# Routing weights of the experts spread by DMA instead of a matmul, and the second layer's tails of two expert pairs issued together

### What is the reference?

```python
flat = _rmsnorm(x, ln2_w).reshape(-1, Cx)                  # 784 tokens an image, 64 features
probs = jax.nn.softmax(flat @ router_w.T, axis=-1)         # 8 experts
tp, ti = jax.lax.top_k(probs, TOPK)                        # 2 of them
tp = tp / (jnp.sum(tp, axis=-1, keepdims=True) + 1e-09)
weights = jnp.sum(tp[..., None] * jax.nn.one_hot(ti, NE, dtype=flat.dtype), axis=1)
out = jnp.zeros_like(flat)
for e in range(NE):
    hh = jax.nn.silu(flat @ w1[e].T) * (flat @ w3[e].T)    # 170 hidden features
    out = out + weights[:, e:e + 1] * (hh @ w2[e].T)
return x + out.reshape(Bx, Tx, Cx)
```

### What does the change do?

The matmul that spread a pair's weights over its rows, its selection matrix, ScalarE's copy of it and the split of the weights into a high and a low part are gone. The eight rows of weights of an image, in SBUF on partitions 0 to 7, are instead copied by eight DMAs, each one row of 784 floats to 64 partitions, into the buffer that held the attention's exponentials. The second layer uses bank 6 for even pairs and bank 7 for odd ones. The tails of an odd pair now lie with their rows exchanged, so that the four tail products of two pairs use the four combinations of row half and column half, and they are issued together after the mains of the odd pair. The last two steps of the second image keep their tails by pairs. VectorE weighs the even pair after these tails, and the odd one a block later. `hh` has four buffers in place of two.

```diff
+            sp.wait_ge(S["pv_ps"], 11 * OWN)
+            for i in range(OWN):
+                sp.wait_ge(S["wts_saved"], 2 * i + 2)
+                for e in range(NE):
+                    at = 64 * (e % 2)
+                    sp.dma_start(bw[i][at:at + 64, e // 2, :], wts[i][e:e + 1, :].unsqueeze(1).broadcast_to([1, 64, TOK])).then_inc(S[f"bw_in{i}"], 16)
...
-        bw = sb("bw", [128, 2, 448])
+        bw = [pt[:, i, :, :] for i in range(OWN)]
-        hh = sb("hh", [128, 2, 3, 448])
+        hh = sb("hh", [128, 4, 3, 448])
...
-                def down(g):
-
-                    c, p = g // 4, g % 4
-                    w = width(c)
-                    if g >= 1:
-                        pe.wait_ge(S["bw_saved"], 8 * j + g)
-                    else:
-                        pe.wait_ge(S["wts_ready"], 2 * j + 2)
+                def mains(g):
+
+                    c, p, G = g // 4, g % 4, 8 * j + g
+                    if G >= 2:
+                        pe.wait_ge(S["z_ready"], G - 1)
+                    elif G == 0:
                         pe.wait_ge(S["den_log"], 2 * OWN)
-                    mm(P[:, 7, 0:w], selp[:, p, :], wts[j][:, tok_cols(c)], start=True,
-                       stop=True).then_inc(S["bw_ps"], 1)
-
-                    pe.wait_ge(S["hh_ready"], 24 * j + 3 * g + 3)
-                    if g >= 1:
-                        pe.wait_ge(S["z_ready"], 8 * j + g)
-                    elif not j:
-                        pe.wait_ge(S["den_log"], 2 * OWN)
-                    for e in range(2):
-                        mm(P[64 * e:64 * e + 64, 6, 0:w], w2[:, 3 * p + e, :], hh[:, g % 2, e, 0:w], start=True,
-                           stop=False)
-                    for e in range(2):
-                        last = mm(P[64 * e:64 * e + 64, 6, 0:w], w2[64 * e:64 * e + TAIL, 3 * p + 2, :],
-                                  hh[64 * e:64 * e + TAIL, g % 2, 2, 0:w], start=False, stop=True)
-                    last.then_inc(S["y_ps"], 1)
+                    pe.wait_ge(S["hh_ready"], 3 * G + 2)
+                    for e in range(2):
+                        mm(P[64 * e:64 * e + 64, 6 + p % 2, 0:width(c)], w2[:, 3 * p + e, :], hh[:, G % 4, e, 0:width(c)],
+                           start=True, stop=False)
+
+                def tails(pairs):
+
+                    for g in pairs:
+                        c, p, G = g // 4, g % 4, 8 * j + g
+                        pe.wait_ge(S["hh_ready"], 3 * G + 3)
+                    for g in pairs:
+                        c, p, G = g // 4, g % 4, 8 * j + g
+                        for e in range(2):
+                            r = tail_row(p, e)
+                            last = mm(P[64 * e:64 * e + 64, 6 + p % 2, 0:width(c)], w2[r:r + TAIL, 3 * p + 2, :],
+                                      hh[r:r + TAIL, G % 4, 2, 0:width(c)], start=False, stop=True)
+                        last.then_inc(S["y_ps"], 1)
 
                 for n in range(26):
                     if n < 24:
                         up(n)
                     if n % 3 == 1 and n > 1:
-                        down(n // 3 - 1)
+                        g = n // 3 - 1
+                        mains(g)
+                        if 8 * j + g >= 14:
+                            tails((g,))
+                        elif g % 2:
+                            tails((g - 1, g))
                     yield
...
-                        act.wait_ge(S["bw_ps"], 8 * j + g + 1)
-                        if g >= 2:
-                            act.wait_ge(S["z_ready"], 8 * j + g - 1)
-                        copy(bw[:, g % 2, 0:w], P[:, 7, 0:w]).then_inc(S["bw_saved"], 1)
...
-                link(V.tensor_tensor(wt[:, :, 0:NE], rs(1), over_tiles(st2[:, 6, :], NE), ALU.mult))
-                V.tensor_copy(wt[:, :, 32:40], wt[:, :, 0:NE]).then_inc(S["wt_ready"], 1)
+                V.tensor_tensor(wt[:], rs(1), over_tiles(st2[:, 6, :], NE), ALU.mult).then_inc(S["wt_ready"], 1)
...
-                low_parts(wts[i], wth, C_LOW32, SPREAD_BANK[i], "wth_ready", "wts_ready", i)
...
+                def weighted(g):
+
+                    c, p, G = g // 4, g % 4, 8 * j + g
+                    w, cols = width(c), tok_cols(c)
+
+                    dve.wait_ge(S["y_ps"], G + 1)
+                    if g == 0:
+                        dve.wait_ge(S[f"bw_in{j}"], 16 * NE)
+                    if G >= 2:
+                        dve.wait_ge(S["z_added"], G - 1)
+                    V.tensor_tensor(zz[:, g % 2, 0:w], bw[j][:, p, cols], P[:, 6 + p % 2, 0:w],
+                                    ALU.mult).then_inc(S["z_ready"], 1)
...
+                    after_tails, one_later = n // 3 - 1, n // 3 - 2
                     if n % 3 == 2 and n > 2:
-                        g = n // 3 - 1
...
+                        if 8 * j + after_tails >= 14:
+                            weighted(after_tails)
+                        elif after_tails % 2:
+                            weighted(after_tails - 1)
+                    if n % 3 == 0 and n > 6 and one_later % 2 and 8 * j + one_later < 14:
+                        weighted(one_later)
...
+def tail_row(p, e):
+
+    return 64 * ((p + e) % 2)
```

More of the change, by code:

```diff
@@ L88 @@
 C_SELL = C_SELH + 3 * 128
-C_PAIR = C_SELL + 3 * 128
-C_DEN = C_PAIR + PAIRS * 128
+C_DEN = C_SELL + 3 * 128
 C_FOLD = C_DEN + 128
 C_LOW64 = C_FOLD + 64
-C_LOW32 = C_LOW64 + 1
-C_MAXROW = C_LOW32 + 1
+C_MAXROW = C_LOW64 + 1
 C_RANK = C_MAXROW + NH
@@ L114, in shape_constants @@
             c[src, (C_SELL if low else C_SELH) + out * 128 + r] = 1
[L115 to L119, removed]
     for r in range(128):
@@ L123, in shape_constants @@
     c[64:, C_LOW64] = -1
-    c[32:64, C_LOW32] = -1
     for h in range(NH):
@@ L174, in vit_block @@
         sel = sb("sel", [128, 6, 128], F32R)
-        selp = sb("selp", [40, PAIRS, 128], F32R)
         idb = sb("idb", [TP, TP], BF16)
@@ L222, in vit_block @@
         mx2 = each("mx2", [TP, NT - 4, NH])
-        wts = each("wts", [40, TOK], F32R)
+        wts = each("wts", [NE, TOK])
         rt = sb("rt", [TP, 8, NT, NE])
-        wt = sb("wt", [TP, NT, 40])
+        wt = sb("wt", [TP, NT, NE])
         first_room = ExitStack()
@@ L264, in vit_block @@
         xmh = sb("xmh", [128, TOK], F32R)
-        wth = xmh[0:40, :]
         early_room = ExitStack()
@@ L446, in vit_block @@
             "wt_ps": "PE: the same turned to rows",
-            "wth_ready": "ACT: their high part",
-            "wts_ready": "DVE: high | low parts",
+            "wts_saved": "ACT: a chunk of those rows in SBUF",
+            **{f"bw_in{i}": f"sync: one expert's row of image {i} on its 64 partitions" for i in range(OWN)},
             "h1_ps": "PE: w1 products of a block",
@@ L453, in vit_block @@
             "hh_ready": "DVE: silu times w3 products",
-            "bw_ps": "PE: a pair's routing weights on its rows",
-            "bw_saved": "ACT: the same in SBUF",
             "y_ps": "PE: w2 products of a pair",
@@ L509, in vit_block @@
         block = ctx.enter_context(nc.Block())
-        D_AFTER, D_ROUTER = 2, 23
+        D_AFTER, D_ROUTER = 2, 22
         SPLIT = [(rraw[:], wr[:, 0:NB], wr[:, NB:], 1)]
@@ L555, in _ @@
                               (own[D:, :], 1.0)]
-            settings = [(ln_bias[:, 0:1], EPS_RMS * EPS_LN), (ln_bias[:, 1:2], EPS_LN), (xs_rows[0][:, :, 0:1], 1.0), (xs_rows[1][:, :, 0:1], 1.0), (wt[:], 0.0)]
+            settings = [(ln_bias[:, 0:1], EPS_RMS * EPS_LN), (ln_bias[:, 1:2], EPS_LN), (xs_rows[0][:, :, 0:1], 1.0), (xs_rows[1][:, :, 0:1], 1.0)]
             for i in range(OWN):
@@ L1081, in after @@
                 pe.wait_ge(S["yn_ready"], 2 * i + 2)
-                if i:
-                    pe.wait_ge(S["wts_ready"], 2)
                 tiled(b, lambda t: yn[:, t * TP:(t + 1) * TP], wo[:], S["wo_ps"])
@@ L1106, in spread @@
                 pe.wait_ge(S["wt_ready"], i + 1)
-                transposes(lambda t: wt[:, t, :], 40, SPREAD_BANK[i], S["wt_ps"])
+                transposes(lambda t: wt[:, t, :], NE, SPREAD_BANK[i], S["wt_ps"])
                 yield
@@ L1128, in up @@
                             if not j:
-                                pe.wait_ge(S["wts_ready"], 2)
+                                pe.wait_ge(S["wts_saved"], 2)
                             else:
@@ L1178, in finish @@
                     else:
-                        pe.wait_ge(S["wts_ready"], 2 * OWN)
+                        pe.wait_ge(S["wts_saved"], 2 * OWN)
                     for t in range(t0, t1):
@@ L1430, in route @@
                 if i:
-                    act.wait_ge(S["wts_ready"], 2 * i)
+                    act.wait_ge(S["xm_ready"], 2 * i)
                 evacuate(xmh, 128, AFTER_BANK[i], "xd2_ps", "xmh_ready", i, 2, 1)
@@ L1440, in spread @@
             def spread(i):
-                evacuate(wth, 40, SPREAD_BANK[i], "wt_ps", "wth_ready", i, 2, 1)
+                evacuate(wts[i], NE, SPREAD_BANK[i], "wt_ps", "wts_saved", i, 2, 1)
                 yield
```

(28 more changed lines are left out.)

### Where does the old version spend its time?

The page is one execution under the profiler, slowest core; times in us unless marked ns, Lnnn a source line. Parts: engine busy times, 40 slices in busy tenths (PEclk is TensorE's granted clock), DMA queues, the critical chain, the costliest instruction groups (busy, mean ns, idle before and its releaser), DMA issues.

```text
span 343.2 us, 8984 instructions; the slowest of 8 cores (339.6 to 343.2 us)
## 1 busy us (share of the span) xinstructions
PE 294.3 (86%) x3828; PEld 181.7 (53%) x3828; DVE 215.3 (63%) x449; ACT 188.4 (55%) x361; POOL 43.7 (13%) x66
## 2 busy tenths in 40 slices
PE   2987679999989996776899699969887997999996
PEld 1241246676666765223776456645445654566563
DVE  2246757888888875457589627754556667645552
ACT  1599758776677752265353234558566473534441
POOL 8001100000000000320020001112320311211211
PEclk9999889999999999698559659999999998999999
DMA  7997000000000000000000000000000000010000
GB/s 177 316 241 160 1 3 4 4 4 4 6 2 5 6 3 4 0 2 0 1 0 2 0 0 2 0 2 0 1 3 1 2 0 0 2 23 0 1 15 11
DMA packets 4376, 8.63 MB, mean 25 GB/s; under 512 B 2512, under 2 KB 3152, under 8 KB 4208
## 3 DMA queue, kind: packets, MB, share of 16 engines
q1 hardware_dynamic: 4336, 8.05, 9.3%
HBM read 7.65 MB, written 0.40 MB: 23 GB/s over the span
## 4 chain that ended last, share of the span: by engine, by line
PE 64%; DVE 18%; ACT 9%; issue 5%; DMA 2%; POOL 1%; SPq 0%; DVEq 0%; ACTq 0%
PE P L1134 10%; PE P L777 7%; PE P L721 6%; PE P L996 5%; PE P L764 5%; PE P L715 4%; PE P L1156 4%; PE P L1159 4%; PE P L1038 3%; DVE mx L1732 3%; PE P L1051 3%; DVE dz_rows L1591 3%; DMA x1f<-in_patches 2%; DVE dsum L1554 2%; PE P L700 2%
## 5 line engine op out<-in xcount | busy, mean ns | idle before, releaser
L1458 ACT ACTIVATE su<-P 128x448 f32<-128x448 f32 (+3 forms) x48 | 23.8, 497 | 37.0 <-PE P L1134 34.7
L1732 DVE TENSOR_REDUCE mx<-P 112x1 f32<-112x336 f32 (+5 forms) x80 | 34.5, 480 | 12.4 <-PE P L999 8.3
L1134 PE MATMUL P<-xm,wmh 128*128 128x448 f32 (+3 forms) x96 | 35.8, 376 | 3.6 <-ACT su L1458 1.8
L1405 ACT ACTIVATE pt<-P 112x672 f32<-112x672 f32 (+3 forms) x44 | 26.0, 642 | 20.6 <-PE P L1038 20.2
L1845 DVE TENSOR_TENSOR hh<-su,P 128x448 f32<-128x448 f32 (+3 forms) x48 | 26.4, 561 | 11.7 <-ACT su L1458 10.7
L1134 PE MATMUL P<-xm,wml 128*128 128x448 f32 (+3 forms) x96 | 32.7, 343 | 0.0
L996 PE MATMUL P<-kx,qx 128*112 128x336 f32 (+4 forms) x80 | 30.2, 437 | 2.8 <-DVE mx L1732 1.4
L1212 ACT ACTIVATE si<-P,fraw 128x512 f32<-128x512 f32 (+1 forms) x26 | 17.4, 669 | 21.8 <-PE P L715 21.8
L777 PEld LDWEIGHTS P<-dz_rows,xs_rows 64*64 64x64 f32 x784 | 21.3, 133 | 10.4 <-DVE dz_rows L1591 10.4
L1134 PEld LDWEIGHTS P<-xm,wmh 128*128 128x128 f32 (+1 forms) x96 | 17.7, 185 | 16.4 <-issue 9.8
L777 PE MATMUL P<-dz_rows,xs_rows 64*64 64x128 f32 x784 | 24.4, 272 | 1.0 <-DVE dz_rows L1591 1.0
(11 more groups left out here) (234 smaller groups left out, 652.2 us busy)
## 6 DMA issues: line engine op xcount, KB each, us to landing
x1f<-in_patches SPq DMA_DIRECT2D x2, 768.0 KB, 11.3
mraw<-in_w SPq DMA_DIRECT2D x2, 724.0 KB, 17.8
x1f<-in_patches SPq DMA_DIRECT2D x1, 832.0 KB, 13.4
con<-in_con SPq DMA_DIRECT2D x1, 823.0 KB, 15.8
rope<-in_rope SPq DMA_DIRECT2D x1, 588.0 KB, 15.8
x1f<-in_patches SPq DMA_DIRECT2D x1, 512.0 KB, 8.4
own<-in_own SPq DMA_DIRECT2D x1, 392.0 KB, 9.6
w<-in_w SPq DMA_DIRECT2D x1, 384.0 KB, 18.3
```

What stands on the lines that cost most here:

```text
L1134: last = mm(P[0:m, b + n % 2, 0:width(c)], w[:, o:o + m], xm[j][:, tok_cols(c)], start=(w is wmh), stop=(w is wml))
L1405: nc.scalar.activation(pt[0:TP, kb % 2, 2 * hp:2 * hp + 2, q0:q1], P[0:TP, b:b + 2, unread:unread + q1 - q0], ACT.Exp, scale=float(HD) ** ...
L1458: nc.scalar.activation(su[0:r, n % 2, 0:w], P[0:r, 2 + n % 2, 0:w], ACT.Silu).then_inc(S["silu_done"], 1)
L1732: V.reduce_max(part, flat[0:TP, o:o + k1 - k0], axis=AX.X).then_inc(S["smax_read"], 1)
```

### How long did it take before?

| what | value |
|---|---|
| median of 3 runs | 346.39 us (343.72 to 346.91) |
| the profiled execution's own time | 344.89 us |
| its span on the slowest core | 343.2 us (all cores 339.6 to 343.2) |
| PE busy | 294.3 us (86% of the span) |
| DVE busy | 215.3 us (63%) |
| ACT busy | 188.4 us (55%) |
| POOL busy | 43.7 us (13%) |
| chain that ended last | PE 64%, DVE 18%, ACT 9%, issue 5%, DMA 2% |

### What was expected?

From 258 us on TensorE was taken to bound the kernel: 5.8 us of broadcast products and 4.6 us of tails saved, 1.5 us given back, net 9 us, so 338 us, range 331 to 358.

### What happened to the run time?

Run time went up by 23.1%.

The kernel takes 426.19 us (median of 4 runs, 423.79 to 427.75) against 346.25 us for the kernel before (4 runs). The ratio is 1.2308, 95% interval 1.2252 to 1.2363: slower by 23%, some 80 us. For the experiments the kernel before was run again, and its time there is 346.04 us, the median of six runs; a seventh of it, 363.44 us, and one run with four neighbouring rows, 442.32 us, fell in a slower state of the chip and are left aside.

What follows compares the result with a forecast made beforehand.

Steps and rivals of the forecast that it cites:

- the schedule left about 15: Between ScalarE freeing at about 255 us and the first weighing after about 272 us: some 15 us for the DMAs.
- The step that failed: Spreading the routing weights by DMA: 1.6 MB an image at 316 GB/s takes 5 us, with fixed costs about 10.
- The rival that was named: Spreading DMAs: 64 copies read one partition at 20 GB/s, 80 us an image; slower was given 0.29.
- The time of the rival: Whole kernel if one partition limits: second image lands about 418 us, 27 us follow, about 445; skill's figure about 400; slower 0.29.
- The gain of the rest: TensorE's chain from 258 us on: net 9 us saved, so 338 us, with the DMAs fitting off the path.
- the broadcast matmul: TensorE's 16 expert steps: the broadcast product leaves the chain, 0.39 or 0.34 us each, eight of each, 5.8 us.
- The joint tails: Second layer: seven double pairs save one tail block each, at most 5.7 us, taken at 80%, 4.6 us.
- 1.5 of it was to be given back: Expert steps: 1.5 us lost to some TensorE waits, as VectorE weighs two pairs in neighbouring steps.
- TensorE's quarters work side by side: Tail products: quarters run side by side, as seen in 784 gradient products of 272 ns within 24.4 us busy.
- a delay by the second weighing: VectorE in neighbouring steps: the second pair's product delays the one that frees a bank; 1.5 us given back for waits.
- The chance: Whole kernel: faster by over 1% 0.62, within 1% 0.09, slower 0.29.
- TensorE's sum: TensorE's chain from 258 us on: 5.8 us and 4.6 us saved, 1.5 us given back, net 9 us.

### Why was the prediction wrong?

The main cause: all 64 copies of an expert's weights are read from one SBUF row, and that source gives 28 GB/s. The 1.6 MB of an image so take 57.5 us, where the schedule left about 15, and the kernel took 426.19 us in place of the 338 forecast. The weighing of an image waits for all eight rows, and VectorE, standing at it, reads no further up products. So TensorE and ScalarE wait for VectorE in their turn (86.4 and 89.2 us), and every engine stops: 87.8 us of waits in VectorE for these DMAs. With each DMA reading 64 different rows (of token values, not of routing weights), and nothing else changed, the DMAs moved 204 GB/s, the waits were gone and the kernel took 338.39 us in place of 426.19, 87.8 us less.

- *The step that failed* priced the broadcast by the loads at the start, a rate of 316 GB/s and one load of 226.5 KB that landed in 2.7 us, hence 5 us an image and about 10 with fixed costs. Those loads bring data into SBUF from outside, the large ones each to 64 partitions or more. No DMA of the kernel before spreads one SBUF row, so the number was carried over to a case of which it told nothing; 10 us became 57.5. With 64 source rows, at 204 GB/s, an image took about 9 us: the size of the copy was priced well, its source was not.
- *The rival that was named* (64 readers of one partition share what a small part of SBUF gives) was the right mechanism, and got 0.29. Its rate was put at a sixteenth of 316 GB/s, 20 GB/s; measured were 28. The Trainium skill ("SBUF — State Buffer", section on the DMA port swizzle) states that groups of eight partitions share a port and that partitions 0 to 3 gave 27.6 GB/s, partitions 0 to 63 196. The traces agree: one row 28, four neighbouring rows 26, 64 rows 204 GB/s. By the map in that section of the Trainium skill partitions 0, 4, 8 and 12 lie on four ports. The 101 GB/s measured from them agree with it, though only a quarter of the DMA engines was busy then, which may have set that rate too.
- *The time of the rival* (about 445 us from rows, about 400 by the Trainium skill's figure) took image 1's DMAs to follow right behind image 0's. They could not: image 1's weights were routed only after the first stall had ended, so no row moved between 315 and 340.6 us. The sum by the trace is 257.5 us until the first DMA, 57.5 for image 0, 25.6 until image 1's rows exist, 57.8 for image 1 and 26.4 to the end: 424.8 us, the span being 424.7. That 445 us came within 19 of the measured time was luck: the rate was put too low and the 25.6 us between the images at nothing.
- *The gain of the rest* was judged well in sum, 338 us forecast and 338.39 measured once the source was no limit. Its parts fit less closely: without the broadcast matmul alone (tails by pairs) the kernel took 340.87 us against 346.04 before, so 5.2 us where 5.8 was forecast. The joint tails brought 2.5 us more (338.39 against 340.87, with overlapping runs), where 4.6 was forecast and 1.5 of it was to be given back. That TensorE's quarters work side by side was inferred from 784 gradient products of 272 ns within 24.4 us busy; that is 8.7 at a time, more than four quarters explain, so it could not price the tails. Eight tail instructions in 0.91 us against four in 0.90 do show it, at almost no cost. Image 1's three shared blocks brought 2.4 us. Image 0's share was mostly lost, because its steps run against VectorE's routing of image 1. There two weighings fall where one did, and beside GpSimd's sum of each weighed pair a routing product of VectorE took 1.19 us in place of 0.22. TensorE waited for VectorE a second time, 0.9 us, and ran some 3 us longer at a granted clock of 0.50; of the 3.2 us that image 0's shared blocks were worth, about 0.5 were left. The forecast named a delay by the second weighing, but not these two parts of it. That this order alone lost it is read from two traces and was not tried apart.
- *The chance* of 0.62 for faster rested on TensorE's sum, which was safe, and on the DMAs' arrival, which was not; the looser of the two should have set it.

### What carries over to other kernels?

Before a DMA replaces an engine's work, price it by where its bytes come from: a copy that reads one SBUF row again and again ran at that row's rate here, 28 GB/s with 93% of the DMA engines' time busy. If rows must be spread by DMA, lay their sources over many partitions first; a step of four between four rows gave four times the rate of neighbours. That is not shown to be enough: the kernels with other source rows spread token values, none with the routing weights laid out so was run, and the one with four rows apart took 348.22 us against 346.04 before. A high DMA share beside a low GB/s pointed to such a source here (0.93 at 28 GB/s), but four neighbouring rows ran as slowly at a share of 0.24. A wait of the consumer for that DMA shows that it counts.

### What was not expected of the hardware?

- The DMA engines showed as 93% busy while 28 to 32 GB/s moved (260 to 300 us of the kernel after). Two kernels whose DMAs read four rows kept only a quarter of them busy (0.24 and 0.25), and the one with rows apart moved 101 GB/s: fewer busy engines, more than three times the rate.
- Four neighbouring rows were slower than one row: 26 against 28 GB/s, 65.2 against 57.5 us an image, and 441.36 us against 426.19 for the kernel. Why is open.
- Over the stalls the granted clock of TensorE stood at 0.50 to 0.51, the lower of its two levels (1.2 GHz), and the first mains after the second stall took 1.69 us against 0.90. By such rows that costs, as an estimate, a microsecond or two behind each stall; the stalls themselves cost over 40.
- VectorE's routing products of 112x56 took 1.19 us in place of 0.22 when GpSimd summed a pair beside them (282.10 and 284.76 us with tails of two pairs), and the same happened on all eight cores.
